# Segmented-memory attention on small tiles of TensorE, with the state's prefix made by vector adds

### What does this kernel compute?

```python
def step(carry, inp):                      # one segment: q_s, k_s, v_s of 8 heads x 32 x 64
    mem, z = carry
    q_s, k_s, v_s = inp
    sq = jax.nn.elu(q_s) + 1.0
    att_mem = sq @ mem / (sq @ z)
    sk = jax.nn.elu(k_s) + 1.0
    mem = mem + jnp.einsum('bhlk,bhlv->bhkv', sk, v_s)
    z = z + sk.sum(axis=-2, keepdims=True).transpose(0, 1, 3, 2)
    att_dot = jax.nn.softmax(jnp.einsum('bhik,bhjk->bhij', q_s, k_s) * scale, axis=-1)
    att = gate * att_mem + (1.0 - gate) * (att_dot @ v_s)
    return ((mem, z), att)
...
x = x + attention(layernorm(x)) @ Wo        # layer 0; seven more layers follow
```

### What was edited?

The values are kept once, in `values_one`, with a column of ones. The increment of each segment is a matmul of its own on 32 rows and 65 columns, and the prefix over the segments is a chain of eight vector adds of 260 columns per stream. The products inside a segment use the 32 rows of the segment straight from the transposed softmax, and `spread_probs` is gone; reads of the state take 64 rows, one head at a time, and `states` holds no zeros. GpSimd fills nothing any more, ScalarE no longer spreads the softmax, and two tiles now use different banks for reads and projections. The second stream's wait on the first one's last state stays. A buffer of its own (`spare`) holds what layer 4 kept in `upto`.

```diff
-        upto = [sb(f"upto{s}", [P, TILES, HEADS, SEGS, DV1]) for s in both]
+        values_one = [sb(f"values_one{s}", [P, TILES, HEADS, DV1]) for s in both]
-        spread_probs = [sb(f"spread_probs{s}", [P, 2, TILES * PAIRS, P]) for s in both]
-        states = [sb(f"states{s}", [P, TILES * SEGS, PAIRS, 2, DV1]) for s in both]
+        states = [sb(f"states{s}", [P, TILES * SEGS, PAIRS, DV1]) for s in both]
...
 GpSimd
+            for s in both:
+                nc.gpsimd.memset(values_one[s][:, :, :, DK:DV1], 1.0).then_inc(made, 1)
...
-                    nc.gpsimd.memset(upto[s][:], 0.0).then_inc(zeroed[s], 1)
-                    yield
-                    nc.gpsimd.memset(states[s][:], 0.0).then_inc(zeroed[s], 1)
-                    yield
-                    nc.gpsimd.memset(spread_probs[s][:], 0.0).then_inc(zeroed[s], 1)
...
 ScalarE
-                        for g in (SEGS - 1, SEGS - 2):
-                            span = slice(0, SEG * (g + 1))
-                            copy(upto[s][span, t, :, g, 0:DK], bank(s, t)[span].rearrange("p (h d) -> p h d", h=HEADS)).then_inc(v_sb[s], 1)
+                        copy(values_one[s][:, t, :, 0:DK], bank(s, t).rearrange("p (h d) -> p h d", h=HEADS)).then_inc(v_sb[s], 1)
...
-                    for g in range(SEGS):
-                        span = slice(SEG * g, SEG * (g + 1))
-                        last = copy(spread_probs[s][span, :, :, span], probsT[s][span])
...
+                        act.wait_ge(in_ps[s], 1)
+                        copy(insideT[s][:, t, :].rearrange("p (c g i) -> p c g i", c=PAIRS, g=SEGS),
+                             ps[s][:, :, tile(t)].rearrange("p g (c i) -> p c g i", c=PAIRS)).then_inc(in_done[s], 1)
...
 TensorE, increments
                         for c in range(PAIRS):
                             for e in range(2):
-                                last = nc.tensor.matmul(bank(s, c)[DK * e:DK * (e + 1), 0:SEGS * DV1], skT[s][:, t, c * P + DK * e:c * P + DK * (e + 1)],
-                                                        upto[s][:, t, 2 * c + e].rearrange("p g d -> p (g d)"), start=True, stop=True)
+                                for g in range(SEGS):
+                                    own = slice(SEG * g, SEG * (g + 1))
+                                    last = nc.tensor.matmul(bank(s, g)[DK * e:DK * (e + 1), c * DV1:(c + 1) * DV1],
+                                                            skT[s][own, t, c * P + DK * e:c * P + DK * (e + 1)],
+                                                            values_one[s][own, t, 2 * c + e, :], start=True, stop=True)
...
 TensorE, products inside a segment
-                        for h in range(HEADS):
-                            last = nc.tensor.matmul(bank(s, 1)[DK * (h % 2):DK * (h % 2 + 1), tile(h // 2)], upto[s][:, t, h, SEGS - 1, 0:DK],
-                                                    spread_probs[s][:, h % 2, t * PAIRS + h // 2, :], start=True, stop=True)
+                    pe.wait_ge(s_turned[s], 1)
+                    pe.wait_ge(state_done[s], SEGS * TILES)
+                    for t in range(TILES):
+                        for c in range(PAIRS):
+                            for e in range(2):
+                                for g in range(SEGS):
+                                    own = slice(SEG * g, SEG * (g + 1))
+                                    at = t * P + c * SEG
+                                    last = nc.tensor.matmul(bank(s, g)[DK * e:DK * (e + 1), at:at + SEG], values_one[s][own, t, 2 * c + e, 0:DK],
+                                                            probsT[s][own, e, t * PAIRS + c, :], start=True, stop=True)
...
 TensorE, reads of the state
-                                last = nc.tensor.matmul(bank(s, 2 + c // 2)[SEG * g:SEG * (g + 1), (c % 2) * 2 * DV1:(c % 2 + 1) * 2 * DV1],
-                                                        sqk[s][:, 2 + c // 2, at:at + SEG],
-                                                        state(s, SEGS * t + g)[:, c].rearrange("p e d -> p (e d)"), start=True, stop=True)
+                                for e in range(2):
+                                    rows = slice(DK * e, DK * (e + 1))
+                                    last = nc.tensor.matmul(bank(s, (2, 0)[t] + e)[SEG * g:SEG * (g + 1), c * DV1:(c + 1) * DV1],
+                                                            sqk[s][rows, 2 + c // 2, at:at + SEG], state(s, SEGS * t + g)[rows, c], start=True, stop=True)
...
 VectorE
-                        for g in range(SEGS - 2):
-                            span = slice(0, SEG * (g + 1))
-                            last = nc.vector.tensor_copy(upto[s][span, t, :, g, 0:DK], upto[s][span, t, :, SEGS - 1, 0:DK])
...
-                        for e in range(2):
-                            mine = slice(DK * e, DK * (e + 1))
-                            nc.vector.tensor_tensor(states[s][mine, SEGS * t:SEGS * (t + 1), :, e, :].rearrange("p g c d -> p c g d"),
-                                                    ps[s][mine, :, 0:SEGS * DV1].rearrange("p c (g d) -> p c g d", g=SEGS),
-                                                    state(s, SEGS * t)[mine, :, e, :].unsqueeze(2).to_broadcast([DK, PAIRS, SEGS, DV1]), ALU.add)\
-                                .then_inc(state_done[s], 1)
+                        for g in range(SEGS):
+                            j = SEGS * t + g
+                            if j > 0:
+                                dve.wait_ge(state_done[s], j)
+                            elif s > 0:
+
+                                dve.wait_ge(state_done[s - 1], SEGS * TILES)
...
+                            nc.vector.tensor_tensor(states[s][:, j].rearrange("p c d -> p (c d)"), bank(s, g)[:, 0:STATE],
+                                                    state(s, j).rearrange("p c d -> p (c d)"), ALU.add).then_inc(state_done[s], 1)
```

More of the change, by code:

```diff
@@ L169, in build @@
         neg_half = sb("neg_half", [P, TILES])
-        state0 = sb("state0", [P, PAIRS, 2, DV1])
+        state0 = sb("state0", [P, PAIRS, DV1])
         x = [sb(f"x{s}", [P, TILES, D]) for s in both]
@@ L214, in build @@
         lprod, lmixed, lmixedT = ([sqk[s][:, i, 0:HALF].rearrange("p (t a) -> p t a", t=TILES) for s in both] for i in range(3))
-        spare = [upto[s][:].rearrange("p t h g d -> p (t h g d)") for s in both]
+        spare = [sb(f"spare{s}", [P, TILES * KV + 2 * HALF]) for s in both]
         kv = [spare[s][:, 0:TILES * KV].rearrange("p (t n) -> p t n", t=TILES) for s in both]
@@ L219, in build @@
                        for i in range(2))
-        weighed = [states[s][:].rearrange("p j c e d -> p (j c e d)")[:, 0:TILES * KV].rearrange("p (t n) -> p t n", t=TILES) for s in both]
+        weighed = [states[s][:].rearrange("p j c d -> p (j c d)")[:, 0:TILES * KV].rearrange("p (t n) -> p t n", t=TILES) for s in both]
         def kv_by_head(s, t):
@@ L263, in build @@
         made, made_v, made_a = sem("made"), sem("made_v"), sem("made_a")
-        zeroed, wo_gated = signal("zeroed"), sem("wo_gated")
+        wo_gated = sem("wo_gated")
         dve_step = signal("dve_step")
@@ L273, in build @@
         qk_ps, qk_exp, qk_elu = (signal(n) for n in ("qk_ps", "qk_exp", "qk_elu"))
-        v_ps, v_sb, v_low = (signal(n) for n in ("v_ps", "v_sb", "v_low"))
-        s_ps, s_sub, s_exp, s_inv, s_probs, s_turned, s_spread = (
-            signal(n) for n in ("s_ps", "s_sub", "s_exp", "s_inv", "s_probs", "s_turned", "s_spread"))
+        v_ps, v_sb = (signal(n) for n in ("v_ps", "v_sb"))
+        s_ps, s_sub, s_exp, s_inv, s_probs, s_turned = (
+            signal(n) for n in ("s_ps", "s_sub", "s_exp", "s_inv", "s_probs", "s_turned"))
         skt_ps, skt_done, upd_ps, state_done = (signal(n) for n in ("skt_ps", "skt_done", "upd_ps", "state_done"))
         lin_ps, att_done = (signal(n) for n in ("lin_ps", "att_done"))
-        in_ps, in_done, attT_ps, attT_done, wo_ps, wo_added = (
-            signal(n) for n in ("in_ps", "in_done", "attT_ps", "attT_done", "wo_ps", "wo_added"))
+        in_ps, in_done, attT_ps, attT_done, wo_ps = (
+            signal(n) for n in ("in_ps", "in_done", "attT_ps", "attT_done", "wo_ps"))
         up_ps, up_act, ff_sq, down_ps = (signal(n) for n in ("up_ps", "up_act", "ff_sq", "down_ps"))
@@ L303, in build @@
         out_dram = out.rearrange("(s t p) d -> s p t d", s=STREAMS, p=P)
-        IDENT, MADE = 2, 13
-        CONSTANTS, GATES, RATE = 7, 9, 12
+        IDENT, MADE = 2, 15
+        CONSTANTS, GATES, RATE = 6, 8, 11
         TANH, SOFTPLUS = 1, 5
@@ L480, in infini @@
                         copy(skT[s][:, t, :], bank(s, t)).then_inc(skt_done[s], 1)
+                    act.wait_ge(s_sub[s], 1)
+                    nc.scalar.activation(probs[s][:], probs[s][:], ACT.Exp, scale=DK ** -0.5).then_inc(s_exp[s], 1)
                     if s == 1:
@@ L676, in infini @@
                     for t in range(TILES):
-                        pe.wait_ge(v_sb[s], 2 * (t + 1))
```

(55 more changed lines are left out.)

66 lines of the change are left out of this document (18 added, 48 removed).

### What did one profiled run look like?

The page is one execution under the profiler, slowest core; times in us unless marked ns, Lnnn a source line. Parts: engine busy times, 40 slices in busy tenths (PEclk is TensorE's granted clock), DMA queues, the critical chain, the costliest instruction groups (busy, mean ns, idle before and its releaser), DMA issues.

```text
span 194.6 us, 2708 instructions; the slowest of 8 cores (178.5 to 194.6 us)
## 1 busy us (share of the span) xinstructions
PE 148.4 (76%) x1031; PEld 106.7 (55%) x1031; DVE 123.2 (63%) x312; ACT 67.3 (35%) x147; POOL 52.5 (27%) x68
## 2 busy tenths in 40 slices
PE   0814940897499999987899797959998779961894
PEld 0604630574278888864455665726643659720683
DVE  4699399799964253488405227789899861546610
ACT  2321802586603625032322222242401122599241
POOL 7594992020020020202400202125530150222310
PEclk9995896698858888888755558886788855886588
DMA  5970000000000000000000000000000000000000
GB/s 78 288 255 0 3 0 0 0 5 3 0 0 3 2 3 0 0 0 0 5 0 0 0 2 0 0 0 3 0 0 0 0 0 0 3 0 2 0 27 27
DMA packets 2189, 3.46 MB, mean 18 GB/s; under 512 B 448, under 2 KB 1536, under 8 KB 2176
## 3 DMA queue, kind: packets, MB, share of 16 engines
q1 hardware_dynamic: 2176, 3.28, 6.1%
HBM read 3.02 MB, written 0.26 MB: 17 GB/s over the span
## 4 chain that ended last, share of the span: by engine, by line
PE 46%; DVE 34%; ACT 7%; issue 4%; POOL 4%; DMA 2%; SPq 0%; DVEq 0%; ACTq 0%; POOLq 0%
PE ps L787 11%; DVE xn L1018 6%; DVE upto L1054 6%; PE ps L796 5%; POOL rstd L360 4%; DVE states L1088 4%; PE ps L698 3%; DVE sqk L1236 3%; PE ps L730 3%; PE ps L755 3%; DVE states L1231 2%; PE ps L841 2%; PE ps L760 2%; DMA x<-x_in 2%; DVE stats L1005 2%
## 5 line engine op out<-in xcount | busy, mean ns | idle before, releaser
L360 POOL TENSOR_TENSOR rstd<-var,neg_half 128x1 f32<-128x1 f32 x32 | 17.0, 548 | 102.2 <-DVE var L1014 102.2
L1018 DVE TENSOR_SCALAR xn<-x,mv,rstd 128x128 f32<-128x128 f32 x32 | 21.1, 660 | 11.3 <-POOL rstd L360 11.3
L639 PE MATMUL ps<-ident,xn 128*128 128x128 f32 x32 | 11.2, 373 | 19.6 <-DVE xn L1018 19.5
L698 PE MATMUL ps<-upto,skT 128*64 128x260 f32 x64 | 11.1, 506 | 11.4 <-ACT skT L431 9.3
L639 PEld LDWEIGHTS ps<-ident,xn 128*128 128x128 f32 x32 | 5.2, 165 | 25.8 <-DVE xn L1018 20.3
L431 ACT ACTIVATE xnT<-ps 128x256 f32<-128x256 f32 x15 | 5.7, 383 | 33.5 <-PE ps L639 33.5
L698 PEld LDWEIGHTS ps<-upto,skT 128*64 128x64 f32 x64 | 6.1, 177 | 15.5 <-issue 13.8
L1054 DVE COPY upto<-upto 32x512 f32<-32x512 f32 (+1 forms) x8 | 11.4, 1483 | 2.9 <-ACT upto L431 2.9
L787 PE MATMUL ps<-xnT,pack_expert 128*128 128x256 f32 x32 | 11.6, 528 | 0.6 <-ACT xnT L431 0.6
L1136 DVE TENSOR_TENSOR qk<-qk 128x512 f32<-128x512 f32 x8 | 5.5, 692 | 9.6 <-ACT qk L511 9.6
L787 PE MATMUL ps<-xnT,pack_l 128*128 128x256 f32 x32 | 10.5, 484 | 1.4 <-ACT xnT L431 1.4
(11 more groups left out here) (170 smaller groups left out, 328.1 us busy)
## 6 DMA issues: line engine op xcount, KB each, us to landing
pack_l<-l_in SPq DMA_DIRECT2D x1, 928.0 KB, 7.0
pack_expert<-expert_in SPq DMA_DIRECT2D x1, 578.0 KB, 9.4
pack_qv<-qv_in SPq DMA_DIRECT2D x1, 512.0 KB, 5.9
pack_l<-l_in SPq DMA_DIRECT2D x1, 385.0 KB, 8.7
x<-x_in SPq DMA_DIRECT2D x2, 128.0 KB, 3.3
pack_k<-k_in SPq DMA_DIRECT2D x1, 256.0 KB, 4.5
out<-x SPq DMA_DIRECT2D x2, 128.0 KB, 1.8
Wout<-wout_in SPq DMA_DIRECT2D x1, 32.0 KB, 8.3
```

Source lines behind the costliest of these rows:

```text
L360: nc.gpsimd.tensor_tensor(rstd[s][:, t:t + 1], var[s][:, t:t + 1], neg_half[:, 0:1], ALU.pow).then_inc(ln_rstd[s], 1)
L639: last = nc.tensor.transpose(bank(s, 0)[:, tile(t)], xn[s][:, t, :], ident[:])
L698: last = nc.tensor.matmul(bank(s, c)[DK * e:DK * (e + 1), 0:SEGS * DV1], skT[s][:, t, c * P + DK * e:c * P + DK * (e + 1)], upto[s][:, t, ...
L1018: nc.vector.tensor_scalar(xn[s][:, t, :], x[s][:, t, :], mv[s][:, t, 0:1], rstd[s][:, t:t + 1], ALU.subtract, ALU.mult).then_inc(xn_done[s ...
```

### What were the times without the change?

| | before |
|---|---|
| median of 3 runs | 191.72 us (190.33 to 192.04) |
| profiled execution, its slowest core's span | 194.6 us |
| spans of the 8 cores | 178.5 to 194.6 us |
| TensorE busy | 148.4 us (76%), 1031 matmul records |
| VectorE busy | 123.2 us (63%), 312 |
| ScalarE busy | 67.3 us (35%), 147 |
| GpSimd busy | 52.5 us (27%), 68 |

### What happened to the run time?

The edit saved 12.8% of the run time.

The changed kernel takes 168.88 us (median of 4 runs, 165.72 to 170.34) against 191.88 us (190.33 to 192.28) for the kernel before: 23.0 us less, a ratio of 0.872 with a 95% interval of 0.865 to 0.879. In some executions of every kernel cores are granted a lower clock and the time is longer: the medians take in all executions, the ratios with an interval only the undisturbed ones.

What follows compares the result with a forecast made beforehand. The first 75 us, the segmented attention, were taken as bound in turn by VectorE and TensorE; savings of 8 + 9 + 3 + 5 + 2.5 = 27.5 us, less 4, give 23.5 us: 191.7 to 168.2 us, range 160 to 177 us.

Steps and rivals of the forecast that it cites:

- The fills: In layer 0, GpSimd's zero fills hold up VectorE: without them first normalisations save 8 us and 32- and 64-row copies 9 us.
- The shorter adds of the prefix, 3 us: In the segmented attention, four VectorE adds of 1.25 us per stream become eight of at most 0.42 us: 3 us saved.
- TensorE's small tiles, 5 + 2.5 us: On TensorE in the segmented attention, small overlapping matmuls save about 5 us on increments and 2.5 us on in-segment products.
- "TensorE becomes the limit", 4 us off: In the segmented attention, TensorE becomes the stage's limit and the streams' fixed order leaves gaps: 4 us off the savings.
- The strongest way to the other side, small matmuls that don't overlap: The attention's 384 small matmuls cost about 0.19 us each, 73 us against some 20: near 225 us; slower by over 1%, 0.02.
- Layers 1 to 7: unchanged, as assumed: The change was taken to act only in the first 75 us, the segmented attention; no saving was counted after it.

### Why was the prediction right, and where it was not?

The prediction said 168.2 us, from 160 to 177 us, and 168.88 us was measured; it put the net gain at 23.5 us, and it was 23.0 us. The main cause of the outcome is that GpSimd's zero fills held VectorE instructions, and the change has no fills. Other parts of the sum were wrong, and their errors cancelled: that the two figures are so close is luck.

**The fills: right in kind and size.** The prediction read a normalisation of 8.8 us and copies of 9.1 us as VectorE held up by GpSimd, 17 us together. (It took the 8.8 us for two normalisations; they are one, which takes 0.35 us elsewhere.) In the kernel before, with all its fills, it was enough to write the VectorE instructions that met them with two inputs instead of one: 176.1 us against 190.5 us, 14.4 us gone. The changed kernel with all the old matmul shapes, adds and copies put back, and no fills, took 171.7 us, 0.904 of before (0.891 to 0.917): 18 to 19 of the 23 us, give or take 2 to 3, go with the fills, together with the layout of the states and with the order and banks of the layer's tail (the products, reads and projections that end it), which that kernel has as the changed one has them. In the traces the first stream of that kernel leaves layer 0 14.8 us earlier than before, and that of the changed kernel 20.5 us earlier, each on its earliest core. That the tail has a hidden part in this is unlikely: with the same two-input forms in both, the new tail without fills left the layer 2.5 us later than the old tail with fills. The 14.8 us and the copies' own time, 2.4 us there, make 17.2 us for the 17 of the sum. What the prediction missed is how far the hold reached: with the other instructions recast, one on 128x4 elements took 5.01 us, to the end of the last fill. In the other direction the fills cost 10.6 us when they were put back into the changed kernel (179.5 us), since there some of them met VectorE waiting.

**The shorter adds of the prefix, 3 us: right.** The old adds cost 1.2 us by the medians of eight-core runs, 3.0 us on the fastest core and 3.5 us in layer 0. The trace has 1.8 us a tile against 2.5 us, as predicted from rows.

**TensorE's small tiles, 5 + 2.5 us: wrong.** This is the step that failed. With the matmuls of layer 0 back in their old shapes the changed kernel took 166.6 us: nothing lost. First, old and new were priced at different clocks. The batch of increments read at 3.3 us ran at a granted clock of 0.58; at full clock the old shape takes 1.9 us (7.7 us for four) and the small one 0.9 us, so that a batch can save 1.0 us and not 2.3. The products were read at 1.28 us a tile, at clock 0.81; at full clock the old shape takes 0.98 us and the small one 0.75 us, 23 ns a matmul, where 20 ns had been carried over from the matmuls of the scores (64 of 32 columns in 1.29 us). Second, three of the four batches of increments ran while VectorE was the limit. Third, the clock: between 22 and 32 us TensorE was busy for 5.5 to 5.7 us with the small shapes and 8.4 to 8.6 us with the old ones, and its granted clock in the next 10 us was 0.50 to 0.84 on the eight cores, against 1.00. The small products and reads, which are on the path, ran mostly at the lower level and took as long as the large ones at the full clock: 14.0 against 13.8 us from the first stream's first product to its end of layer 0.

**"TensorE becomes the limit", 4 us off: right in part only.** From 15.4 to 31 us the chain of waits of the changed kernel stays on VectorE; between 22 and 32 us VectorE is busy for 9.5 us and TensorE for 5.7 us. From 31 us to the end of the first stream's layer 0, at 47 us, the chain runs mostly through TensorE. The discount was not due: the fills, copies and adds came through in full, 20.7 us in layer 0 for the 20 that the sum has. So in layer 0 the forecast is 7.5 us too high for savings that never came and 4 us too low for the discount. What made up for the difference is outside its account: on the one core with equal mean clock in both profiles the whole gain was 19.6 us, and the slowest cores, which are what is measured, gained 23.0 us.

**The strongest way to the other side, small matmuls that don't overlap: did not happen**, but there was something to it. Issued twice, they made the kernel 16.9 us slower for 11.4 us more of busy time, as TensorE's pauses marked "issue" rose from 3.4 to 13.9 us on the slowest core and its clock stayed at 0.50 to 0.53 from 32 to 52 us.

**Layers 1 to 7: unchanged, as assumed.** On the one core with equal mean clock in both profiles (0.913 and 0.914) they took 113.0 and 113.7 us. The other cores of the profiled execution of before had a lower clock (0.74 to 0.83), so their spans say nothing on this.

What stays open: the share of the tail's order and banks and of the state's layout, which no run changed alone; the 3.4 us by which the slowest cores gained more than the core at equal clock; whether TensorE's idle time is what lowered its clock, which was seen with the small shapes but not tried by itself; and the cause of the pauses. That they wait for instructions to be brought in is an inference from packets on the instruction queue (8 with 1031 matmul records, before and with the old shapes; 12 with 1543; 18 with 2311) and was not tried by itself.

### What carries over to other kernels?

When one VectorE instruction takes many times what its kind usually takes, look at what GpSimd does in the same microseconds before anything else: a fill can hold copies and `tensor_scalar`, however small, to the end of the whole run of fills. Either take the buffer's zeros away, as here, or give the few instructions in its way two SBUF inputs; count the longer form. And before a saving on an engine is added to a sum, look at which engine is busy in that stretch once the first obstacle is gone, and at the granted clock of the rows that the prices are taken from: here 3.6 us less busy time of TensorE on the increments were worth nothing, as most of it fell where VectorE was the limit, and as TensorE ran at a lower clock afterwards.

### What did the runs show of the hardware?

- VectorE was not let in between fills that GpSimd issued back to back: 8.80 us for a normalisation that takes 0.35 us, across three fills. The Trainium skill's page SBUF — State Buffer, section Who interferes with whom, has the later one blocked for the whole instruction of the other; here the hold lasted for the run of three.
- The same operation with two SBUF inputs ran beside a fill in its usual 0.35 us (128x128). Beside a GpSimd product that reads SBUF, a two-input instruction of 0.69 us took 1.43 us (in the changed kernel, at 20.1 us), and one such product on GpSimd took 2.62 us for its usual 1.04 us.
- TensorE pauses for up to 2.0 us inside long runs of small matmuls, with no semaphore to wait for: in layer 0 of the changed kernel 3.4 us on the slowest core and 0.5 to 3.6 us on the eight; with the small matmuls twice 13.9 us, and single pauses up to 2.5 us. With large matmuls in their place the matmuls' waits on that stretch hold none marked so, on any core.
- The same products took 1.49 us at a granted clock of 1.00 (64 of 32x32, 23 ns each) and 2.05 us at 0.50. The lower clock came after a stretch in which TensorE was busy for 5.5 to 5.7 of 10 us; where it was busy for 8.4 to 8.6 us the clock stayed at 1.00.
